# Two-layer graph network with a dense 8192 x 8192 adjacency: the products with W1 as three one-pass products of high and low parts

**Profile.** How to read it: one execution, slowest core, us unless ns; L and a number is a source line. 1 busy time by engine, 2 the same in 40 slices (tenths; PEclk the granted TensorE clock), 3 DMA queues, 4 the chain that set the end, 5 groups by cost and what they waited for, 6 DMA issues and landing times.

```text
span 1441.3 us, 16793 instructions
## 1 busy us (share of the span) xinstructions
PE 1431.5 (99%) x6388; PEld 1179.8 (82%) x6388; DVE 1078.6 (75%) x1045; ACT 904.9 (63%) x945; POOL 0.2 (0%) x4
## 2 busy tenths in 40 slices
PE   8999999999999999999999999999999999999998
PEld 6888888888888888888888888888888888888776
DVE  6999999977777766767667667667667567677887
ACT  6888878766666655656556555556545455555676
POOL 0000000000000000000000000000000000000000
PEclk9999999999999999999999999999999999999999
DMA  9999999999999988888888888888888788989894
GB/s 383 408 409 401 407 401 399 328 331 327 320 332 325 323 274 287 295 283 288 266 280 278 278 265 279 268 262 280 265 262 266 251 256 296 324 298 328 294 325 175
DMA packets 125792, 443.89 MB, mean 308 GB/s; under 512 B 13968, under 2 KB 14736, under 8 KB 125712
## 3 DMA queue, kind: packets, MB, share of 16 engines
q1 hardware_dynamic: 125424, 442.42, 87.9%
q10 hardware_dynamic: 288, 0.39, 0.1%
HBM read 438.57 MB, written 4.19 MB: 307 GB/s over the span
## 4 chain that ended last, share of the span: by engine, by line
PE 98%; DMA 1%; DVE 0%; ACT 0%; SPq 0%; issue 0%
PE one L635 14%; PE one L637 14%; PE one L636 14%; PE again L637 11%; PE again L635 11%; PE again L636 11%; PE two L637 6%; PE two L635 6%; PE two L636 6%; PE again L632 1%; PE small L645 1%; PE one L660 1%; DMA a_raw<-a_t 1%; DVE side L515 0%; DVE stats L525 0%; DVE a_lo L468 0%
## 5 line engine op out<-in xcount | busy, mean ns | idle before, releaser
L468 DVE TENSOR_TENSOR a_lo<-a_raw,a_hi 128x1024 fp32r<-128x1024 f32 x798 | 971.0, 1224 | 339.5 <-ACT a_hi L370 295.4
L370 ACT CAST a_hi<-a_raw 128x1024 fp32r<-128x1024 f32 x798 | 838.4, 1051 | 519.3 <-PE two L637 332.3
L635 PE MATMUL one<-a_hi,x_lo 128*128 128x512 f32 x882 | 344.6, 391 | 2.1 <-DVE a_lo L468 2.0
L636 PE MATMUL one<-a_hi,x_hi 128*128 128x512 f32 x882 | 343.2, 389 | 0.0
L637 PE MATMUL one<-a_lo,x_hi 128*128 128x512 f32 x882 | 343.2, 389 | 0.0
L635 PE MATMUL again<-a_hi,h_lo 128*128 128x512 f32 x586 | 233.5, 399 | 0.0
L637 PE MATMUL again<-a_lo,h_hi 128*128 128x512 f32 x586 | 228.2, 389 | 0.0
L636 PE MATMUL again<-a_hi,h_hi 128*128 128x512 f32 x586 | 228.1, 389 | 0.0
L635 PEld LDWEIGHTS one<-a_hi,x_lo 128*128 128x128 f32 x882 | 165.6, 188 | 37.4 <-issue 2.8
L637 PEld LDWEIGHTS one<-a_lo,x_hi 128*128 128x128 f32 x882 | 165.5, 188 | 34.4
L636 PEld LDWEIGHTS one<-a_hi,x_hi 128*128 128x128 f32 x882 | 165.6, 188 | 34.0
(11 more groups left out here) (72 smaller groups left out, 481.1 us busy)
## 6 DMA issues: line engine op xcount, KB each, us to landing
a_raw<-a_t SPq DMA_DIRECT2D x811, 512.0 KB, 5.2
x_again<-x_n SPq DMA_DIRECT2D x16, 256.0 KB, 4.7
side<-x_n SPq DMA_DIRECT2D x15, 256.0 KB, 6.6
out<-x_again SPq DMA_DIRECT2D x15, 256.0 KB, 5.2
h_lo_place<-a_t SPq DMA_DIRECT2D x6, 512.0 KB, 7.0
x_hi_place<-a_t SPq DMA_DIRECT2D x3, 512.0 KB, 6.2
side<-x_n ACTq DMA_DIRECT2D x1, 256.0 KB, 4.2
w_sb<-w SPq DMA_DIRECT2D x2, 64.0 KB, 5.2
```

The source lines that it names most:

```text
L370: nc.scalar.copy(hi(n), raw(n)).then_inc(a_hi_made, 1)
L468: nc.vector.tensor_tensor(lo(n), raw(n), hi(n), ALU.subtract).then_inc(a_lo_made, 1)
L635: nc.tensor.matmul(total(s), lo_of[:, c.kb, k], hi(n)[:, t, :], start=begins, stop=False)
L636: nc.tensor.matmul(total(s), hi_of[:, c.kb, k], hi(n)[:, t, :], start=False, stop=False)
```

**Starting point.**

| what | value |
|---|---|
| median of three runs | 1443.26 us |
| the profiled execution, its own time | 1443.24 us |
| its span in the trace | 1441.3 us |
| mean granted clock of TensorE | 0.999 of full speed |
| TensorE (PE) busy | 1431.5 us, 99% |
| TensorE weight loads (PEld) busy | 1179.8 us, 82% |
| VectorE (DVE) busy | 1078.6 us, 75% |
| ScalarE (ACT) busy | 904.9 us, 63% |
| chain that ended last | PE 98%, DMA 1% |
| all waits of PE matmuls for another engine | 2.0 + 1.0 + 0.6 + 0.5 us |

**Task.**

```python
def _L0_gnn_ref(x, A, W1, b1, W2, b2):
    h = jax.nn.relu(jnp.matmul(A, jnp.matmul(x, W1)) + b1)
    h = jax.nn.relu(jnp.matmul(A, jnp.matmul(h, W2)) + b2)
    return h
x = _layernorm(x + _L0_gnn_ref(x, adj, L0_gnn_W1, L0_gnn_b1, L0_gnn_W2, L0_gnn_b2), axis=-1)
```

**Patch.** The sum of a block row is split as A is: ScalarE rounds it to `s_hi`, VectorE subtracts to make `s_lo`, W1 is split once into `w1_hi` and `w1_lo`, and each of the four float32 products of a row becomes three float32r products. For the last row, `sum_h` moves one chunk later. `a_used`, `h_summed` and the like are semaphores; declarations of them and of the tiles are left out here.

```diff
-        s_sb = sb("s_sb", [P, BLOCK])
+        s_hi = sb("s_hi", [P, BLOCK], F32R)
+        s_lo = sb("s_lo", [P, BLOCK], F32R)
+        w1_hi = sb("w1_hi", [P, D], F32R)
+        w1_lo = sb("w1_lo", [P, D], F32R)
...
@@ -378,9 +382,17 @@
                 act.wait_ge(x_in[kb], 16)
                 nc.scalar.copy(x_hi[:, kb, :], side[:, kb, :]).then_inc(x_hi_made, 1)
 
+            def round_s(r):
+
+                act.wait_ge(a_used, plan.last["one", r] + 1)
+                if r > 0:
+                    act.wait_ge(h_summed, r)
+                nc.scalar.copy(s_hi[:, :], bank_of(r)).then_inc(s_hi_made, 1)
+
             def seed_b1(r):
                 if r == 0:
                     act.wait_ge(w1_in, 32)
+                    nc.scalar.copy(w1_hi[:, :], w1_sb[:, :]).then_inc(w1_hi_made, 1)
                     act.wait_ge(a_used, 1)
                 else:
                     act.wait_ge(h_lo_made, r)
@@ -432,6 +444,7 @@
             for n in range(plan.closing):
                 if n - 4 in plan.row_of_last:
                     seed_b1(plan.row_of_last[n - 4])
+                    round_s(plan.row_of_last[n - 4])
                 if n - 7 in plan.row_of_last:
                     round_h(plan.row_of_last[n - 7])
                 if n in plan.x_split_at:
@@ -443,6 +456,8 @@
 
             seed_b1(last_row)
             for w, i in plan.order:
+                if w == 1 and i == 1:
+                    round_s(last_row)
                 if w == 0 and i == 2:
                     round_h(last_row)
                 if i == 2 and w >= LATER:
@@ -478,12 +493,12 @@
                 nc.vector.tensor_tensor(x_lo[:, kb, :], side[:, kb, :], x_hi[:, kb, :],
                                         ALU.subtract).then_inc(x_lo_made, 1)
 
-            def take_s(r):
-
-                dve.wait_ge(a_used, plan.last["one", r] + 1)
-                if r > 0:
-                    dve.wait_ge(h_summed, r)
-                nc.vector.tensor_copy(s_sb[:, :], bank_of(r)).then_inc(s_made, 1)
+            def rest_of_s(r):
+                if r == 0:
+                    dve.wait_ge(w1_hi_made, 1)
+                    nc.vector.tensor_tensor(w1_lo[:, :], w1_sb[:, :], w1_hi[:, :], ALU.subtract).then_inc(w1_lo_made, 1)
+                dve.wait_ge(s_hi_made, r + 1)
+                nc.vector.tensor_tensor(s_lo[:, :], bank_of(r), s_hi[:, :], ALU.subtract).then_inc(s_made, 1)
 
             def rest_of_h(r):
                 dve.wait_ge(h_hi_made, r + 1)
@@ -558,7 +573,7 @@
             rest_of_x(0)
             for n in range(plan.closing):
                 if n - 4 in plan.row_of_last:
-                    take_s(plan.row_of_last[n - 4])
+                    rest_of_s(plan.row_of_last[n - 4])
                 if n - 7 in plan.row_of_last:
                     rest_of_h(plan.row_of_last[n - 7])
                 if n in plan.x_split_at:
@@ -575,8 +590,8 @@
                 if plan.last[s] + HI >= plan.closing:
                     take_out(s)
             for w, i in plan.order:
-                if i == 1 and w == 0:
-                    take_s(last_row)
+                if i == 1 and w == 1:
+                    rest_of_s(last_row)
                 if i == 2 and w == 0:
                     rest_of_h(last_row)
                 if i == 1 and w >= 2:
@@ -640,10 +655,15 @@
             def sum_h(r):
 
                 pe.wait_ge(b1_seeded, r + 1)
+                if r == 0:
+                    pe.wait_ge(w1_lo_made, 1)
                 pe.wait_ge(s_made, r + 1)
                 for t in range(TILES):
-                    last = nc.tensor.matmul(small[:, t * D:(t + 1) * D], s_sb[:, t * P:(t + 1) * P], w1_sb[:, :],
-                                            start=False, stop=True, skip_group_check=True)
+                    place, k = small[:, t * D:(t + 1) * D], slice(t * P, (t + 1) * P)
+                    nc.tensor.matmul(place, s_lo[:, k], w1_hi[:, :], start=False, stop=False, skip_group_check=True)
+                    nc.tensor.matmul(place, s_hi[:, k], w1_hi[:, :], start=False, stop=False, skip_group_check=True)
+                    last = nc.tensor.matmul(place, s_hi[:, k], w1_lo[:, :], start=False, stop=True,
+                                            skip_group_check=True)
                 last.then_inc(h_summed, 1)
 
             def sum_out(w):
@@ -691,7 +711,7 @@
                 if w == 0 and i == CHUNKS:
                     pe.wait_ge(h_lo_made, blocks)
                 sum_chunk(plan.at[w, i])
-                if w == 0 and i == 0:
+                if w == 0 and i == 1:
                     sum_h(last_row)
                 if w >= 1 and i == (2 if w == 1 else 1):
                     sum_out(w - 1)
```

More of the change, by code:

```diff
@@ L230, in gnn_kernel @@
         x_hi_made, x_lo_made = sem("x_hi_made"), sem("x_lo_made")
-        b1_seeded, s_made, h_summed = sem("b1_seeded"), sem("s_made"), sem("h_summed")
+        b1_seeded, s_hi_made, s_made, h_summed = sem("b1_seeded"), sem("s_hi_made"), sem("s_made"), sem("h_summed")
+        w1_hi_made, w1_lo_made = sem("w1_hi_made"), sem("w1_lo_made")
         h_raw_made, h_hi_made, h_lo_made = sem("h_raw_made"), sem("h_hi_made"), sem("h_lo_made")
```

**Estimate beforehand.** It took TensorE to bound the kernel everywhere: twelve load-paced instructions for eight add 0.43 to 0.55 us a row, 7 to 9 us over 16 rows, nothing for the hand-over. It predicted 1450.5 us, range 1441.3 to 1473 us.

**Outcome.** Run time went up by 0.58%.

| | before | after |
|---|---|---|
| median | 1443.24 us (4 runs, 1443.04 to 1443.48) | 1451.59 us (4 runs, 1451.56 to 1451.69) |
| ratio after / before | | 1.0058, 95% interval 1.0045 to 1.007 |
| span of the profiled execution | 1441.3 us | 1449.8 us |
| its own time | 1443.24 us | 1451.62 us |
| mean granted clock of TensorE | 0.999 | 0.999 |

What follows compares the result with a forecast made beforehand.

Steps and rivals of the forecast that it cites:

- TensorE bounds the kernel, so only its own stream counts: Whole kernel: TensorE is 98% of the chain that ended last, so the change counts by its effect on TensorE's stream.
- The load, not the columns, sets the pace of the new products: Twelve float32r products a row: each 128 x 128 load takes 0.11 to 0.12 us, adding 0.43 to 0.55 us a row.
- the two rivals: New products: quarter-rate streaming, 1472 us, chance 3 in 10; or fully overlapping loads, 1441.8 us, chance 1 in 4.
- Loads that overlap fully, as the way to the other side: New products: columns set the pace, 12 x 0.067 is 0.8 us, 0.09 us a row less, 1441.8 us; 1 in 4.
- A narrow float32r product at a quarter of the rate: New products: each takes about 0.227 us, twelve take 2.72 us, and the time is 1472 us; chance 3 in 10.
- No cost for the longer way of the sum through ScalarE and VectorE, nor for the last row's products one chunk later: Sum's hand-over: 1.3 us and some latency, hidden by two chunks of six wide products (2.7 us), last row too; nothing added.
- The forecast of 7 to 9 us: TensorE's groups over 16 rows: twelve loads cost 1.32 to 1.44 us against 0.893 us before, 7 to 9 us more.

**Why the prediction was right, and what it left out.**

**The main cause.** The change takes more weight loads to stream the columns faster, and in these narrow products the loads set the pace. A float32 product of 128 x 128 x 128 is two instructions with a load each (128 instructions and 128 loads for 64 products in the trace); three float32r products are three. In a run of such products one instruction follows the other after 0.11 us, whichever of the two kinds it is, so the four slices of a row went from 8 x 0.11 to 12 x 0.11 us, from 0.893 to 1.353 us, and with the wide products right behind by 0.49 us a row. Over 16 rows that is 7.8 us. With the float32 products alone put back into the changed schedule, the kernel took 1443.79 us against 1451.59 us, 7.8 us of the 8.35 us measured. The rest is a hole at the start of the closing stage.

**TensorE bounds the kernel, so only its own stream counts.** Right. Its busy time grew by 9.0 us and the span by 8.5. ScalarE's 11.9 us of new work and the wait of VectorE for it left two neighbouring rows 87.94 us apart, as before the change, when the products alone were put back.

**The load, not the columns, sets the pace of the new products, at 0.11 to 0.12 us.** Right, and it was the step that decided the sign. The prediction took the figure from two loads that stood 0.11 us apart behind a group, without proof that this was the load's own time, and gave the two rivals 3 in 10 and 1 in 4. Its range, 1441.3 to 1473 us, held the times of both, so that the measured time lies inside it says little of the mechanism. Two runs show it. Halving the columns of each new product left the starts 0.11 us apart (1451.16 us). Halving the width of each load, with all columns streamed, took them to 0.06 us (1442.50 us). In the kernel before, halving the columns of the float32 products left their group at 0.893 us and the time at 1443.71 us. The Trainium skill, in "TensorE: Matmul & The Clock Gate", section "LDWEIGHTS (loading the stationary operand)", gives the time of a load as its columns divided by 1.2 per ns; an estimate from it is 107 ns for 128 columns and 53 ns for 64. The traces agree at 128, with 0.11 us from start to start. At 64 they show 0.06 us, which does not contradict it, but the columns streamed would take as long.

**Loads that overlap fully, as the way to the other side.** Refuted for 128 columns of weights. A pace of 0.06 us was met only when the load was half as wide; then twelve products cost 0.77 to 0.78 us and the kernel took 1442.50 us, near the 0.8 us and 1441.8 us that the prediction gave this case. Its figures don't fit each other here: it has about 0.06 us for a product, of which twelve are 0.72 us, and then 0.067 us, of which twelve are the 0.8. The forecast of the time doesn't use them.

**A narrow float32r product at a quarter of the rate, 0.227 us each and 1472 us in all.** Refuted by the trace of the changed kernel: the narrow products start 0.11 us apart, and in the first pair of each group, and with the loads halved, a product of 128 columns was followed after 0.06 us.

**No cost for the longer way of the sum through ScalarE and VectorE, nor for the last row's products one chunk later.** Right for the rows in the stream; the sum was ready in time in each. For the last row the forecast was too small by 0.5 to 0.7 us. It looked at whether the sum would be ready for its products, and it was: its low part was made by 1337.02 us and the products began at 1338.23. It did not look at what waits behind the products: ScalarE takes `h_hi` of the last row ahead of the next chunk of A, and since the products came one chunk (1.36 us) later, that chunk's low part, ready 1.10 us early before the change, was 0.16 us late for TensorE, which went on 0.31 us late. The trace shows this hole, and the kernel with the float32 products in the changed schedule has it too. By the traces it is the later place that makes it, since the way from the products to the low part takes about 3 us in both kernels. No run moves the place alone. The longer hand-over is behind it only in so far as it asks for the later place: in the earlier one TensorE would have come to the products at 1336.87 us, 0.15 us before the sum was ready.

**The sum.** The products cost 7.8 us, measured between two kernels that differ in nothing else on TensorE, and the closing stage 0.5 us by the medians (0.7 us by the trace). The forecast of 7 to 9 us had the first term right and took the second as nothing. Its single figure, 1450.5 us, adds 7.2 us and lies 1.1 us under the measured time: 0.5 to 0.7 us are the closing stage, and most of the rest is that it priced the group alone, 0.46 us a row, where a row grew by 0.49.

**What to carry to other kernels.**

Count the weight loads of narrow products before their column passes: where each product streams only 128 columns, a float32 product (two loads) was cheaper than three one-pass products of high and low parts (three loads), though its columns take longer (an instruction of 512 columns took 0.43 us in float32 and 0.227 us in float32r). Where each load serves 512 columns, as in this kernel's wide products, the split pays by these figures: 3 x 0.227 = 0.68 us against 2 x 0.43 = 0.86 us. To tell which of the two sets the pace, halve the one and then the other, and read the distance between starts. And when a step moves later in a stream, look at what the other engines do only behind it.

**What the runs showed of the hardware.**

- In a run of 128-column products, each with its own load of 128 x 128 float32 or float32r weights, starts are 0.11 us apart, whether an instruction is one of a float32 product's two (0.893 us for eight) or a float32r product, and with 64 streamed columns as with 128 (granted clock 0.999 of full, the level of 2.4 GHz). With 64 columns of weights and 128 streamed columns they are 0.06 us apart.
- The first pair of such a group, right behind a wide product, is closer: 0.06 us, and 0.02 us with 64 streamed columns.
- A float32 instruction of 512 columns took 0.43 us, a float32r one 0.227 us.
- The record of a load shrinks with its width too, from 0.19 to 0.14 us.
- The Trainium skill, in "TensorE: Matmul & The Clock Gate", section "Back-to-back issue gap", gives about 81 ns as the sustained spacing of load and matmul pairs at 128 columns. The traces here differ, with 0.11 us at 128 columns of four-byte weights, and the measurement decides. In the section "Weight-path perf modes — Fast Weight Load (FWL) and DoubleRow" of that page the Trainium skill says that the fast load is on when there are 128 weights and the type isn't FP32. That would fit the slower pace; no run here loads weights of another type.
- A group of twelve narrow products also slowed the wide products behind it a little: a row grew by 0.49 us where the group itself grew by 0.46. What does it is not shown.
